# Edge loop of a graph-attention kernel: attention columns as three bf16 parts, their products at a turn's tail, and a reordered score chain

### What is the reference?

```python
xn = _layernorm(x, axis=-1)                       # x: (3125, 256)
h_all = jnp.einsum('nf,rof->rno', xn, W).reshape(8, n, 8, 32)
h_src, h_dst = h_all[edge_type, src], h_all[edge_type, dst]
scores = jnp.einsum('ehd,hd->eh', h_src, attn_src) + jnp.einsum('ehd,hd->eh', h_dst, attn_dst)
scores = jnp.where(scores > 0, scores, 0.2 * scores)
amax = jnp.maximum(jax.ops.segment_max(scores, dst, num_segments=n), 0.0)
w = jnp.exp(scores - amax[dst])
w = w / (jax.ops.segment_sum(w, dst, num_segments=n) + 1e-12)[dst]
out = jax.ops.segment_sum(h_src * w[..., None], dst, num_segments=n)
```

### Which lines change?

`adst` is stored as three bf16 parts whose sum is the fp32 value, split by VectorE in the block loop, and `ohT` (zeros and ones) becomes bf16; 16 fp32 products a group become 48 bf16 ones. TensorE makes them at the end of a turn, for the group of the next one. Two copies of the score chain move from VectorE to ScalarE, the maximum over forward and backward scan is had by scanning backward over the forward scan's result, the leaky scores `sT` move from PSUM to SBUF, and the messages and the one-hot work of ScalarE are spread in another way. The diff, cut to its core:

```diff
@@ -160,7 +160,8 @@
         brow = sb("brow", [P, 512], I32)
         brk = sb("brk", [P, NSG, P + 1])
         brk_sum = sb("brk_sum", [P, NSG, 2])
-        adst = sb("adst", [P, NB, H * R])
+        adst = sb("adst", [P, NB, 3 * H * R], BF16)
+        ad_rest = sb("ad_rest", [P, H * R])
 
 
         weights = sb("weights", [P, 4096])
@@ -210,10 +211,11 @@
 
         SLOTS = 18
         idle = sb("idle", [P, 2])
-        ohT = edging([P, SG, P])
+        ohT = edging([P, SG, P], BF16)
         sel = edging([P, R, SG, H])
         a_src = edging([P, SG, H])
         fifth = edging([P, P])
+        sT = edging([P, P])
         brk2 = edging([P, 2])
         brk_g = edging([P, P + 1])
         run = edging([P, 2, P])
@@ -546,12 +548,16 @@
                     else:
                         own.link(ins)
 
+            def square(n, so, t0, t1):
+                if t0 == 0:
+                    act.wait_ge(S("msg_ps"), (n + 1) * SG)
+                for t in range(t0, t1):
+                    s_.activation(oh[so][:, t, :], iota_row[:, 0:P], ACT.Square, bias=dstlT[:, ds(n * SG + t, 1)], scale=-1.0).then_inc(S("squared"), 1)
+
             def one_hots(n, so):
-                act.wait_ge(S("msg_ps"), (n + 1) * SG)
-                for t in range(SG):
-                    s_.activation(oh[so][:, t, :], iota_row[:, 0:P], ACT.Square, bias=dstlT[:, ds(n * SG + t, 1)], scale=-1.0).then_inc(S("squared"), 1)
                 act.wait_ge(S("squared"), n * SG + SG)
                 s_.activation(oh[so], oh[so], ACT.Relu, bias=ones[:, 0:1], scale=-1.0).then_inc(S("oh_ready"), 1)
+
             def chunk(qn, s, n):
                 for c in range(FC):
                     act.wait_ge(S("q_ps"), qn * FC + c + 1)
@@ -562,12 +568,13 @@
             with act.Fori(0, NCH // 2) as i:
                 for s in range(2):
                     chunk(i * 2 + s, s, 512)
+            square(0, 0, 0, SG)
             one_hots(0, 0)
             chunk(NCH, NCH % 2, TAIL)
 
             def square_dst(n):
                 act.wait_ge(S("dst_bc_here"), (n + 1) * 16)
-                act.wait_ge(S("dsc_ps"), n * 2)
+                act.wait_ge(S("dsc_ps"), n)
                 s_.activation(ohT[:, :, :], dst_bc[:, :, :], ACT.Square, bias=step_no[:, 0:1], scale=-1.0).then_inc(S("dst_bc_taken"), 1)
 
             def dst_one_hots(n):
@@ -587,26 +594,33 @@
                 if not scores:
                     return
                 n, slot = g_ + 1, (u + 1) % 3
-                if more:
-                    one_hots(n + 1, (u + 2) % 3)
                 act.wait_ge(S(f"rows_here{slot}"), (third + (u + 1) // 3 + 1) * SG * 16)
                 s_.activation(a_src[:, :, :], rows[:, slot, :, F:ROW], ACT.Copy).then_inc(S("asrc_ready"), 1)
+                if more:
+                    square_dst(n + 1)
+                    square(n + 1, (u + 2) % 3, 0, 6)
                 act.wait_ge(S("scoreT_ps"), n + 1)
                 s_.activation(fifth[:, :], pb[4][:, 0:P], ACT.Copy, scale=0.2).then_inc(S("fifth_ready"), 1)
                 if more:
-                    square_dst(n + 1)
+                    dst_one_hots(n + 1)
+                act.wait_ge(S("ends_ps"), n + 1)
+                act.wait_ge(S("breaks_taken"), n + 1)
+                s_.activation(chunk_row[0:1, 0:2, :, 1:SG + 1], pb[5][0:1, 0:2 * P].rearrange("p (k t h) -> p k h t", k=2, h=H), ACT.Copy).then_inc(S("ends_taken"), 1)
+                act.wait_ge(S("carried"), n + 1)
+                s_.activation(carry_flat[0:1, :, :].rearrange("p k (t h) -> p k t h", h=H), carry_both, ACT.Copy).then_inc(S("carry_ready"), 1)
+                if more:
+                    square(n + 1, (u + 2) % 3, 6, SG)
                 act.wait_ge(S("fac_ps"), n + 1)
                 s_.activation(pb[5][:, 16:16 + H], pb[5][:, 8:8 + H], ACT.Exp).then_inc(S("fac_ready"), 1)
-                if more:
-                    dst_one_hots(n + 1)
                 act.wait_ge(S("below_ready"), n + 1)
-                s_.activation(wT[:, :], below[:, :], ACT.Exp).then_inc(S("exp_ready"), 1)
+                s_.activation(wT[:, :], below[:, :], ACT.Exp, scale=-1.0).then_inc(S("exp_ready"), 1)
                 if more:
                     stage_breaks(n + 1)
                 act.wait_ge(S("w_ps"), n + 1)
                 s_.activation(rows[:, slot, :, F:ROW], pb[0][:, 0:P].rearrange("p (t h) -> p t h", h=H), ACT.Copy).then_inc(S("w_ready"), 1)
                 if more:
                     take_breaks(n + 1)
+                    one_hots(n + 1, (u + 2) % 3)
 
             act.wait_ge(S("proj_taken"), NB + 1)
             square_dst(0)
@@ -836,6 +850,16 @@
 
             regs = [pe.alloc_register(f"pe_block{k}") for k in range(8)]
 
+            def dst_scores(n):
+                for half in range(2):
+                    bs = load_blocks(pe, brow[0:1, ds(n * SG + half * 8, 8)], NB - 1, regs)
+                    pe.wait_ge(S("ohT_ready"), n + 1)
+                    for t in range(half * 8, half * 8 + 8):
+                        for k in range(3):
+                            ins = mm(pb[2 + half][:, t % 8 * H * R:(t % 8 + 1) * H * R], ohT[:, t, :],
+                                     adst[:, ds(bs[t % 8], 1), k * H * R:(k + 1) * H * R].rearrange("p b k -> p (b k)"), start=k == 0, stop=k == 2)
+                ins.then_inc(S("dsc_ps"), 1)
+
             def breaks(n):
                 pe.wait_ge(S("breaks_here"), (n + 1) * 2)
                 for k in range(2):
@@ -855,47 +879,40 @@
                         pe.wait_ge(S("acc_added"), g_ * SG + t + 1)
                         mm(sums[(u * SG + t) % 3][:, 0:ROW], oh[mo][:, t, :], rows[:, slot, t, :], start=True, stop=True).then_inc(S("msg_ps"), 1)
 
-                def dst_scores(half):
-                    bs = load_blocks(pe, brow[0:1, ds(n * SG + half * 8, 8)], NB - 1, regs)
-                    pe.wait_ge(S("ohT_ready"), n + 1)
-                    for t in range(half * 8, half * 8 + 8):
-                        ins = mm(pb[2 + half][:, t % 8 * H * R:(t % 8 + 1) * H * R], ohT[:, t, :], adst[:, ds(bs[t % 8], 1), :].rearrange("p b k -> p (b k)"),
-                                 start=True, stop=True)
-                    ins.then_inc(S("dsc_ps"), 1)
                 if not scores:
                     send(0, SG)
                     return
-                dst_scores(0)
-                dst_scores(1)
-                send(0, 6)
                 pe.wait_ge(S("breaks_taken"), n + 1)
-                pe.wait_ge(S("sel_ready"), (n + 1) * 2)
+                pe.wait_ge(S("sel_ready"), n + 1)
+                for r in range(R):
+                    mm(pb[4][:, 0:P], sel[:, r, :, :].rearrange("p t h -> p (t h)"), ident[:, :], start=r == 0, stop=False)
                 pe.wait_ge(S("asrc_ready"), n + 1)
-                mm(pb[4][:, 0:P], a_src[:, :, :].rearrange("p t h -> p (t h)"), ident[:, :], start=True, stop=False)
-                for r in range(R):
-                    ins = mm(pb[4][:, 0:P], sel[:, r, :, :].rearrange("p t h -> p (t h)"), ident[:, :], start=False, stop=r == R - 1)
-                ins.then_inc(S("scoreT_ps"), 1)
-                send(6, 8)
+                mm(pb[4][:, 0:P], a_src[:, :, :].rearrange("p t h -> p (t h)"), ident[:, :], start=False, stop=True).then_inc(S("scoreT_ps"), 1)
+                send(0, 3)
                 pe.wait_ge(S("ends_ready"), n + 1)
                 for k, col in enumerate((run[:, 0, P - 1:P], run[:, 1, 0:1])):
                     ins = tr(pb[5][0:1, k * P:(k + 1) * P], col, ident[:, :])
                 ins.then_inc(S("ends_ps"), 1)
-                send(8, 10)
+                send(3, 6)
                 pe.wait_ge(S("carry_ready"), n + 1)
                 for k in range(2):
                     ins = mm(pb[5][:, k:k + 1], carry_flat[0:1, k, :], ones[0:1, 0:1], start=True, stop=True)
                 ins.then_inc(S("seg0_ps"), 1)
-                send(10, 12)
+                send(6, 9)
                 pe.wait_ge(S("seg0_taken"), n + 1)
                 pe.wait_ge(S("oh_ready"), n + 1)
                 mm(pb[5][:, 8:8 + H], oh[so][0:1, 0, :], ex[0:1, 2, :], start=True, stop=True).then_inc(S("fac_ps"), 1)
-                send(12, 14)
+                send(9, 11)
                 pe.wait_ge(S("exp_ready"), n + 1)
                 tr(pb[0][:, 0:P], wT[:, :], ident[:, :]).then_inc(S("w_ps"), 1)
-                send(14, 16)
+                send(11, 13)
                 if more:
                     breaks(n + 1)
-
+                send(13, 16)
+                if more:
+                    dst_scores(n + 1)
+
+            dst_scores(0)
             breaks(0)
             turn(-1, -1, 0, messages=False)
             with pe.Fori(0, NSG // 3) as i:
@@ -1112,7 +1129,13 @@
                 dve.wait_ge(S("v_ready"), b + 1)
                 ts(kmin[:, s, :], pb[5 + s][:, 0:F], 0.0, None, ALU.min).then_inc(S("kmin_ready"), 1)
                 dve.wait_ge(S("ad_ps"), b + 1)
```

(68 more changed lines are left out.)

### Where does the old version spend its time?

The page is one execution under the profiler, slowest core; times in us unless marked ns, Lnnn a source line. Parts: engine busy times, 40 slices in busy tenths (PEclk is TensorE's granted clock), DMA queues, the critical chain, the costliest instruction groups (busy, mean ns, idle before and its releaser), DMA issues.

```text
span 1269.5 us, 18041 instructions
## 1 busy us (share of the span) xinstructions
PE 1039.0 (82%) x4694; PEld 768.7 (61%) x4695; DVE 781.8 (62%) x1640; ACT 557.7 (44%) x1292; POOL 484.9 (38%) x515
## 2 busy tenths in 40 slices
PE   3999999997895777788777887787887755999798
PEld 3877777775454656566565666565666532333587
DVE  3622222225894477877778776787676786777333
ACT  2234334341342546445546464464464103775053
POOL 3100000004646057666666675676665041333000
PEclk9699999998897599978889887999697876999599
DMA  7122222221423145444444443444444010000011
GB/s 253 42 103 102 102 118 121 102 102 68 143 61 102 37 122 162 125 153 128 130 152 131 156 143 119 141 144 135 145 127 118 1 50 1 0 0 0 1 45 55
DMA packets 42397, 125.04 MB, mean 98 GB/s; under 512 B 9732, under 2 KB 21250, under 8 KB 35843
## 3 DMA queue, kind: packets, MB, share of 16 engines
q0 software_dynamic: 20288, 57.31, 16.5%
q1 hardware_dynamic: 18366, 64.28, 13.0%
q10 hardware_dynamic: 3716, 3.15, 0.8%
HBM read 93.16 MB, written 31.55 MB: 98 GB/s over the span
## 4 chain that ended last, share of the span: by engine, by line
PE 64%; DVE 17%; ACT 8%; issue 7%; POOL 2%; SPq 1%; DVEq 1%; DMA 0%; ACTq 0%; POOLq 0%
PE bank L778 14%; PE bank L856 11%; PE bank L862 10%; PE bank L876 4%; ACT work L575 3%; PE bank L1023 3%; PE bank L767 3%; DVE work L1186 3%; DVE work L1148 3%; PE bank L943 2%; PE bank L950 2%; ACT work L647 2%; DVE arena L1216 2%; PE bank L886 1%; DVE work L1221 1%
## 5 line engine op out<-in xcount | busy, mean ns | idle before, releaser
L439 POOL DMA_INDIRECT arena<-table,idxT x416 | 398.8, 959 | 250.1 <-issue 118.3
L1216 DVE TENSOR_TENSOR arena<-arena,bank 128x264 f32 x416 | 177.1, 426 | 79.4 <-PE bank L856 70.5
L778 PE MATMUL bank<-arena,spare 128*128 128x264 f32 x800 | 190.2, 392 | 7.1 <-ACT arena L525 7.1
L856 PE MATMUL bank<-arena,weights 128*128 128x264 f32 x576 | 177.1, 448 | 0.4 <-DVE arena L1216 0.3
L778 PEld LDWEIGHTS bank<-arena,spare 128*128 128x128 f32 x800 | 149.6, 192 | 31.2 <-ACT arena L525 7.5
L862 PEld LDWEIGHTS bank<-adst,work 128*128 128x128 f32 x832 | 125.7, 241 | 10.4 <-issue 8.4
L862 PE MATMUL bank<-adst,work 128*128 x832 | 129.3, 326 | 3.2 <-issue 3.2
L856 PEld LDWEIGHTS bank<-arena,weights 128*128 128x128 f32 x576 | 112.9, 218 | 26.2 <-DVE arena L1216 6.4
L1120 DVE COPY arena<-bank 128x264 f32<-128x264 f32 x100 | 43.3, 433 | 131.5 <-PE bank L778 131.5
L1207 DVE TENSOR_TENSOR arena<-arena,bank 128x2048 f32<-128x2048 f32 x52 | 118.6, 2281 | 2.8 <-ACT arena L607 2.1
L427 POOL TENSOR_TENSOR x_sb<-x_sb,bproj_b 128x6400 f32<-128x6400 f32 x1 | 13.7, 13698 | 256.2 <-PE bank L760 256.2
(11 more groups left out here) (269 smaller groups left out, 1648.6 us busy)
## 6 DMA issues: line engine op xcount, KB each, us to landing
dst_bc<-dstl SPq DMA_DIRECT2D x26, 1024.0 KB, 5.1
table<-arena SPq DMA_DIRECT2D x25, 1056.0 KB, 3.9
arena<-table,idxT POOLq DMA_INDIRECT x416, 2.8
x_sb<-in_x SPq DMA_DIRECT2D x1, 3072.0 KB
out<-spare SPq DMA_DIRECT2D x24, 128.0 KB
arena<-in_L_gnn_W ACTq DMA_DIRECT2D x1, 2048.0 KB
tiles<-arena SPq DMA_DIRECT2D x1, 1032.0 KB, 5.6
weights<-in_L_mix_Wkv ACTq DMA_DIRECT2D x1, 512.0 KB
```

Source lines behind the costliest of these rows:

```text
L439: g.indirect_dma_start(rows[:, g_ % 3, t, :], None, table_rows, bass.IndirectOffsetOnAxis(idxT[:, k:k + 1].bitcast(U32), 0)).then_inc(S(f" ...
L778: ins = mm(pb[2 + r % 2][:, 0:ROW], xnT[:, s, c, :], w_t[:, c, r, :], start=(c == 0), stop=(c == FC - 1))
L856: mm(sums[(u * SG + t) % 3][:, 0:ROW], oh[mo][:, t, :], rows[:, slot, t, :], start=True, stop=True).then_inc(S("msg_ps"), 1)
L1216: tt(at, at, sums[(u * SG + t) % 3][:, 0:ROW], ALU.add).wait_op(S("acc_added"), added_before, "sem-ge").then_inc(S("acc_added"), 1)
```

### How long did it take before?

| what | value |
|---|---|
| time, median of 3 runs | 1281.69 us |
| profiled execution, its time / its span | 1271.28 us / 1269.5 us |
| busy, share of the span: PE, DVE, ACT, POOL | 82%, 62%, 44%, 38% |
| granted TensorE clock over the span | 0.882 |
| busy in 450 to 950 us (edge loop): PE, DVE, ACT, POOL | 394.9, 381.6, 268.2, 328.5 us of 500 |
| one gather on POOL inside a row of them | 0.95 us busy, 0.30 us of issue before the next |
| POOL's wait for messages, once in 16 gathers | 2.81 us at 703.0, 1.88 us at 724.6 |
| block loop, one quarter (8 products, fp32) in the chain | L778 x16: 3.62 us, then 3.56 us |

### Did it help?

Run time went up by 9.1%.

The change made the kernel slower: 1393.58 us (median of 10 runs, 1387.35 to 1400.41) against 1281.28 us of the kernel before beside it, a ratio of 1.0907 with a 95% interval of 1.0862 to 1.0951. The profiled execution has a span of 1395.6 us against 1269.5, and the granted TensorE clock over the span fell from 0.882 to 0.815.

The account below looks back on a forecast made before the run. No engine was held full in the edge loop, VectorE busiest, POOL's gathers capping the gain. Per turn 4.3 + 1.1 - 2.3 - about 1 = 2.1 us, 52 over 25 turns, less near 3: net 48, 1282 to 1234 us, range 1208 to 1268.

Parts of the forecast that it names:

- A turn loses 4.3 us of waits and 1.1 us of VectorE's work: Edge loop: VectorE's waits for messages and the leaky copy go, 4.3 us a turn, and two copies and one maximum, 1.1 us.
- The 48 short products take 3.0 us, half of an fp32 record's 0.124 us each: One-hot products of a turn: 32 records of 0.124 us become 48 half as wide, at half the time each, 3.0 us.
- Of these 3.0 us, 2.3 stay exposed behind the last adds: End of a turn: VectorE still has two or three adds after the last message, so about 2.3 us of idleness is left.
- The wait for the leaky copy nearly vanishes: Edge loop: transposes and leaky copy run under the first weighing, so VectorE's 36.2 us wait should nearly vanish.
- The split of adst costs near 3 us: Block loop: four short VectorE operations per block, under the 3.6 us of products, add near 3 us in all.
- POOL's gathers, 20.0 us a group, cap the gain: Edge loop: POOL's gathers, 16 x 1.25 = 20.0 us a group, cap the gain just below the forecast 21.3 us turn.
- The way to the other side: Turn's tail: 48 register-addressed products cost issue, 0.124 us each, 6 us exposed; about 1300 us; chance 0.05 for slower by over 1%.

### Why was the prediction wrong?

**The main cause.** In each turn TensorE makes 48 one-hot products whose block of adst is found through a register. TensorE's queue issues such a product only every 0.13 us, at full and at half array clock alike, though at a fixed address one follows the other in 0.029 us. With the loads of block numbers this makes a block of 7.19 us at the end of the turn (the tail), during which VectorE waits 6.7 us with nothing to do. With the same 48 products at fixed addresses the tail took 1.41 us and the kernel 1193.8 us instead of 1393.6. With the first of each three alone addressed by a register, and the loads kept, the tail took 3.1 us and the kernel 1280.2 us. Length does most of this by itself: with fixed addresses and five times the products, 7.0 us without a hole, the kernel took 1378.5 us, of which about 21 us, an estimate, were a hole that this kernel alone has once in three turns.

**Step by step.**

- *A turn loses 4.3 us of waits and 1.1 us of VectorE's work.* The work did go: outside its waits VectorE went from 18.8 to 17.6 us a turn. The waits did not; they rose from 4.6 to 10.7 us. One term was too small even without the long tail: all waits for messages were to go but for about 1 us, and 2.0 us a turn of them stayed, 2.1 us with fp32 products at the tail and 1.5 us with fixed addresses.
- *The 48 short products take 3.0 us, half of an fp32 record's 0.124 us each.* This is the step that failed. It took the record time for the array's and scaled it by the width of the operands. The array's own time for a product turned out to be 0.029 us, but the pace was the queue's, 0.13 us for each product with its register operation. A record of 0.124 us in the kernel before was array time at full clock; its 16 products at 0.25 us each were slow enough to hide an issue of 0.12 to 0.13 us. The tail measured 7.19 us.
- *Of these 3.0 us, 2.3 stay exposed behind the last adds.* Of a 3.96 us block of fp32 products at the same place VectorE waited 77.5 us in 500 / 23.87 = 20.9 turns, 3.7 us. So only about 0.3 us is hidden there, not 0.7. In the kernel after it waited 114.6 us in 17 waits, 6.7 of 7.2 us.
- *The wait for the leaky copy nearly vanishes.* It went from 1.7 to 1.8 us a turn, because the transposes ran at half clock and took 3.76 us instead of 1.80. With the fp32 products at the tail they took 2.02 us and that wait was 1.0 us in all of 450 to 950 us: the reordering does take it away, the sparse tail in front brings it back.
- *The split of adst costs near 3 us.* No run isolates it: the start of the edge loop moves by more than this between kernels with the same split. (52 less near 3 is 49, not 48; nothing hangs on it.)
- *POOL's gathers, 20.0 us a group, cap the gain.* No turn of the kernel after came near it, but those of the kernel with fixed addresses did: 20.45 us on average, and most of them 20.0 to 20.2 us.
- *The way to the other side* named the mechanism, issue at 0.124 us for each product, and put the time at about 1300 us with a chance of 5%. The pace was right within a few per cent, by luck: 0.124 us was half the time of an fp32 product in the array, taken for the time of an issue. Its 6 us left out the hole of 0.92 us between the halves, and it was added to a sum whose other gains (the leaky copy's wait, the messages) depended on a short tail. The chance was too low: the register operations of the kernel before start 0.124 us apart, and this could be read from its trace.

**Share of the clock.** The granted clock in 450 to 950 us was 0.74 instead of 0.88. Two comparisons bound what this cost beyond the length of the tail. With fp32 products at the same place a turn took 23.87 instead of 28.33 us, 4.46 us less, of which the tail was 3.23 us; 1.23 us a turn are left, 31 us in all. With the dense tail of nearly the same length the turns without a hole took 26.7 us, 1.6 us less than in the changed kernel, 40 us in all. So about 30 to 40 us of the 112 go with the sparse tail's lower clock and the rest mostly with its length. This is an estimate, as both kernels differ in more than the clock. Where a tail is short the split is another: against fixed addresses (20.45 us a turn), one register in three costs 3.4 us a turn. The tail is 3.1 - 1.4 = 1.7 us of it, the transposes at half clock are 3.75 - 2.02 = 1.7 us in every second turn, 0.8 us on average, and the rest was not split.

**Share of the reordering.** Place and order with fp32 products gave 1285.3 us, 0.9% slower than before: 1.3 us of VectorE's work and the leaky copy's wait were gained each turn and 3.7 us of exposed tail paid. Three bf16 parts with the old place and order gave 1364.4 us. So most of the loss, 7.2 of 9.1%, comes with the parts wherever they stand.

### What carries over to other kernels?

When an operation on TensorE is cut into more and shorter ones, look at what stands before each in the queue. If each takes its address from a register, count them at the pace at which the queue's register operations start, 0.13 us here, and not at the array's. Here the fp32 products of 0.25 us hid that pace and the loads of the registers; the bf16 ones laid both bare. A block moved to a place where the next engine has nothing left to do costs nearly its full length (6.7 of 7.2 us here), so its length has to be known from rows of the same kind of operation. And when a test kernel is built to have one property, such as a dense tail, look in its trace for holes that only it has before its time is compared.

### What did the runs show of the hardware?

- A bf16 product of 64 columns with its own 128x128 weight load ran every 0.029 us at fixed addresses, and every 0.13 us with the moving operand's address from a register; 32 fixed ones set between 16 of the latter added 0.06 to 0.07 us to each half. The register operation itself is 46 ns; what the other 80 ns are was not tried. The pace was the same at 1.00 and 0.50 of the clock (3.10 and 3.17 us for 24), while 16 fp32 products took 3.98 us at 1.00 and 6.9 us at 0.50.
- The Trainium skill, page "TensorE: Matmul & The Clock Gate", section "Wait — 56ns, not 53.3ns?", gives the time from one matmul's start to the next at full clock, back to back, as N / 2.4 GHz plus about 2.5 ns; its measurements are for 128 and 512 columns. For 64 columns this would be 29.2 ns, an estimate from that page. The run with fixed addresses agrees with 1.41 us / 48 = 29.4 ns, with a weight load record for each product.
- The loads of block numbers took 0.59 us on TensorE's queue. The Trainium skill, page "DMA: Bandwidth & Descriptors", section "Latency and other measured facts", states a floor of about 600 ns for such a load; the trace agrees. On VectorE's queue the load of 16 numbers took 1.1 us.
- A TensorE that the profile shows as busy can still lose its clock. Products 0.124 us apart were shown as busy for 2.58 of 2.60 us, and the granted clock then fell to 0.50. In the kernel with the dense tail, products 0.029 us apart, it stayed at 1.00 for all of the 7.0 us, and through the transposes where no hole of over 3 us came before them. The Trainium skill, page "TensorE: Matmul & The Clock Gate", section "What's actually happening", has it that activity is what releases the throttle, and the two tails agree.
